# First projections through four PSUM banks, and exponentials scaled on GpSimd ahead of their turning

**Trace summary.** How to read it: one execution, slowest core, us unless ns; L and a number is a source line. 1 busy time by engine, 2 the same in 40 slices (tenths; PEclk the granted TensorE clock), 3 DMA queues, 4 the chain that set the end, 5 groups by cost and what they waited for, 6 DMA issues and landing times. The chain is left out here.

```text
span 2047.9 us, 50784 instructions
## 1 busy us (share of the span) xinstructions
PE 1742.7 (85%) x17080; PEld 1297.5 (63%) x17080; DVE 1358.1 (66%) x3682; ACT 1279.7 (62%) x5559; POOL 784.8 (38%) x811
## 2 busy tenths in 40 slices
PE   3689999999998798599999999998899229999980
PEld 2256666666666576156666666666577129999980
DVE  1278887888887577267777777776676606676661
ACT  0288888888888333277878787876455116666650
POOL 3233343433320366323222323220232177776426
PEclk9899999999999999599999999999899559999995
DMA  3000000000700000000000000000410023434332
GB/s 82 6 12 7 7 12 7 12 7 11 208 2 2 1 1 1 5 5 4 5 4 5 3 5 4 3 2 2 119 32 27 7 68 121 118 112 130 96 91 79
DMA packets 111278, 72.93 MB, mean 36 GB/s; under 512 B 18208, under 2 KB 104224, under 8 KB 111072
## 3 DMA queue, kind: packets, MB, share of 16 engines
q1 hardware_dynamic: 97552, 46.92, 8.1%
q0 software_dynamic: 9824, 21.78, 3.7%
q10 hardware_dynamic: 3696, 1.58, 0.3%
HBM read 36.68 MB, written 33.55 MB: 34 GB/s over the span
## 5 line engine op out<-in xcount | busy, mean ns | idle before, releaser
L504 ACT ACTIVATE a_e<-a_ps_s,a_nmax 128x128 f32<-128x128 f32 (+1 forms) x2048 | 678.6, 375 | 142.4 <-DVE a_nmax L613 142.1
L504 ACT ACTIVATION_READ_ACCUMULATOR a_e<-a_ps_s,a_nmax 128x1 f32 x2048 | 484.5, 237 | 0.0
L777 POOL COPY a_rden_wide<-a_rden 128x512 f32<-128x512 f32 x128 | 78.2, 611 | 769.5 <-DVE a_rden L633 769.5
L613 DVE TENSOR_REDUCE a_nmax<-a_ps_s 128x4 f32<-128x512 f32 (+1 forms) x512 | 283.7, 576 | 106.3 <-PE a_ps_s L381 106.3
L394 PEld LDWEIGHTS a_ps_t<-ident,a_e 128*128 128x128 f32 (+1 forms) x2048 | 237.8, 145 | 163.1 <-issue 81.2
L394 PE MATMUL a_ps_t<-ident,a_e 128*128 128x128 f32 (+1 forms) x2048 | 322.8, 280 | 11.6 <-ACT a_e L504 10.2
L1520 ACT ACTIVATE moe_h<-moe_ps_h,moe_w 128x128 f32<-128x128 f32 x640 | 182.5, 368 | 100.3 <-PE moe_ps_h L1474 98.0
L626 DVE COPY a_eT<-a_ps_t 77x512 f32<-77x512 f32 x256 | 174.1, 680 | 58.9 <-PE a_ps_t L394 57.1
L622 DVE TENSOR_TENSOR a_eT<-a_ps_t,later 128x512 f32<-128x512 f32 x256 | 174.8, 683 | 44.1 <-PE a_ps_t L394 43.2
L1474 PE MATMUL moe_ps_h<-moe_xT,moe_w 128*128 128x128 f32 x1280 | 171.3, 277 | 5.7 <-ACT moe_xT L1510 5.7
L1486 PE MATMUL moe_ps_y<-moe_w,moe_h 128*128 128x128 f32 x1280 | 170.0, 276 | 0.3 <-ACT moe_h L1520 0.3
(11 more groups left out here) (192 smaller groups left out, 2973.1 us busy)
## 6 DMA issues: line engine op xcount, KB each, us to landing
x_slots<-zeros SPq DMA_DIRECT2D x4, 2560.0 KB, 20.2
moe_x<-x_slots SPq DMA_DIRECT2D x160, 64.0 KB
y_slots<-moe_y SPq DMA_DIRECT2D x160, 64.0 KB
a_xin<-in_x SPq DMA_DIRECT2D x16, 256.0 KB, 2.9
a2m_xin<-in_x SPq DMA_DIRECT2D x16, 256.0 KB, 2.9
out<-xr POOLq DMA_DIRECT2D x8, 512.0 KB, 4.7
w<-in_W SPq DMA_DIRECT2D x1, 2048.0 KB, 8.7
w<-in_W SPq DMA_DIRECT2D x8, 256.0 KB, 4.5
```

The source lines that it names most:

```text
L504: last = nc.scalar.activation(e[:, j, b, :], ps_s[j][:, b * WIDE:b * WIDE + keys], ACT.Exp, bias=nmax[:, j, b:b + 1], accum_out=den[:, n % ...
L613: nc.vector.tensor_reduce(nmax[:, j, :], s, axis=AX.X, op=ALU.max, negate=True).then_inc(maxed, 1)
```

**Starting point.**

| what | value |
|---|---|
| time, median of 3 | 2048.9 us |
| profiled execution: time, span | 2049.6 us, 2047.9 us |
| busy, whole span: PE, DVE, ACT, POOL | 85%, 66%, 62%, 38% |
| steady second block (920 to 1380 us), busy of 460 us: PE, DVE, ACT, POOL | 456.25, 345.34, 362.78, 128.68 us |
| first exponential of two chunks in a row, second block | 937.98 and 946.56 us |
| scores of chunk 0: first block, second block | 84.63 us, 862.94 us |

**Computes.**

```python
xn = _ln(x, lnx_g, lnx_b); yn = _ln(y, lny_g, lny_b)
q = einsum('bsc,hcd->bhsd', xn, wq); k = einsum('btc,hcd->bhtd', yn, wk); v = einsum('btc,hcd->bhtd', yn, wv)
a = softmax(einsum('bhsd,bhtd->bhst', q, k) * D ** (-0.5), axis=-1)     # 16 heads, D = 32
if causal: a = a * mask                                                  # first block, after the softmax
o = einsum('bhst,bhtd->bhsd', a, v)
x_out = x + o.reshape(...) @ li1_w + li1_b
```

**Patch.** Three things. Group 0's pieces go through four banks in turn instead of one, the scores, maxima and exponentials of chunk 0 move in among them, and GpSimd does the second normalisation of groups 0 and 1 ahead of their residual additions. In the second block (SCALED) GpSimd multiplies each head's exponentials by their reciprocal sums before they are turned, the reciprocals are taken head by head, and the spreading, turning and copying of the reciprocals go; there two of a chunk's four turns follow the next scores. In the first block the reciprocals and their spreading change places with neighbours in their engines' order.

```diff
+        first_banks = [ps_p, ps_o, ps_t[0], ps_t[1]]
+        def bank_of(g, i):
+            return first_banks[i % len(first_banks)] if g == 0 else ps_p
+        FIRST = max(i for i, piece_ in enumerate(pieces) if piece_[2] in "qk" and piece_[3] == 0) + 1
...
             def piece(g, i):
-                eng_, n = taken(g, i - 1) if i else taken(g - 1, NP - 1)
-                if due(n):
+                bank = bank_of(g, i)
+                if g > 0:
+                    eng_, n = taken(g, i - 1) if i else taken(g - 1, NP - 1)
+                    pe.wait_ge(taken_sem[eng_], n)
+                elif i >= len(first_banks):
+                    eng_, n = taken(g, i - len(first_banks))
                     pe.wait_ge(taken_sem[eng_], n)
...
             def turn(n, j):
-                pe.wait_ge(exped, i + 1)
+                pe.wait_ge(e_scaled if SCALED else exped, i + 1)
...
+            def chunk_scaled(n):                       # TensorE
+                place(n, "A")
+                if n > 0:
+                    turn(n - 1, 2)
+                    turn(n - 1, 3)
+                if n > 1:
+                    values(n - 2)
+                place(n, "B")
+                turn(n, 0)
+                if n > HC:
+                    project_out(n - HC - 1)
+                place(n, "C")
+                turn(n, 1)
+                place(n, "D")
+                if n + 1 < CHUNKS:
+                    scores(n + 1)
...
-            for i in range(NP):
+            for i in range(FIRST):
                 piece(0, i)
             scores(0)
+            for i in range(FIRST, NP):
+                piece(0, i)
+            pe.wait_ge(taken_act, taken_per_group["act"])
+            pe.wait_ge(taken_dve, taken_per_group["dve"])
             for n in range(CHUNKS):
-                chunk(n)
...
-            for i in range(NP):                        # ScalarE
+            for i in range(FIRST):
                 take(0, i, 0)
-            for n in range(CHUNKS):
+            share = -(-(NP - FIRST) // HPC)
+            for j in range(HPC):
+                exps(0, j)
+                for i in range(FIRST + j * share, min(FIRST + (j + 1) * share, NP)):
+                    take(0, i, 0)
+            for where in "ABCD":
+                place(0, where)
+            for n in range(1, CHUNKS):
                 chunk(n)
...
+            def reciprocal(n, j):                      # VectorE
+                dve.wait_ge(exped, n * HPC + j + 1)
+                nc.vector.reciprocal(rden[n % 2][:, j, :], den[:, n % HC * HPC + j, :]).then_inc(recip, 1)
...
+                if SCALED:
+                    nc.vector.tensor_copy(oT[g % 2][:, c, :], ps_o[:, :]).then_inc(oT_done, 1)
...
+            def chunk_scaled(n):                       # VectorE
+                if n > 0:
+                    reciprocal(n - 1, 3)
+                    for j in range(3):
+                        maxima(n, j)
+                    take_turned(n - 1, 2)
+                    take_turned(n - 1, 3)
+                reciprocal(n, 0)
+                if n > 1:
+                    normalise(n - 2)
+                if n > 0:
+                    maxima(n, 3)
+                place(n, "B")
+                reciprocal(n, 1)
+                take_turned(n, 0)
+                if n > HC:
+                    residual(n - HC - 1)
+                reciprocal(n, 2)
...
+                take_turned(n, 1)
...
+                place(n, "D")
...
                 if g == 0:
+                    for j in range(HPC):
+                        maxima(0, j)
                     for i in range(NP):
                         take_v(0, i, 0)
...
+            def scale(n, j):                           # GpSimd
+                pool.wait_ge(recip, n * HPC + j + 1)
+                by = rden[n % 2][:, j, :].unsqueeze(2).to_broadcast([P, BG, keys])
+                nc.gpsimd.tensor_tensor(e[:, j, :, :], e[:, j, :, :], by, ALU.mult).then_inc(e_scaled, 1)
...
             def chunk(n):
-                if n > 0:
-                    spread(n - 1)
+                if SCALED and n > 0:
+                    scale(n - 1, 3)
                 if exists(g + 2):
                     if c == 1:
                         first(g + 2, g % 2)
                     elif c == 2:
                         residuals(g + 2)
                     elif c == 3:
                         second(g + 2, g % 2)
+                if n > 0 and not SCALED:
+                    spread(n - 1)
+                if SCALED:
+                    for j in range(3):
+                        scale(n, j)
...
             for g in range(2):
                 first(g, g)
+                second(g, g)
                 residuals(g)
-                second(g, g)
```

More of the change, by code:

```diff
@@ L220, in attention @@
     CHUNKS = G * HC
+    SCALED = not self_attn
     if self_attn:
@@ L275, in attention @@
         rden = [sb(f"rden{i}", [P, HPC, BG]) for i in range(2)]
-        rden_wide = sb("rden_wide", [P, BG, HPC, HEAD_D])
+        rden_wide = sb("rden_wide", [P, BG, HPC, HEAD_D]) if not SCALED else None
         eT = sb("eT", [keys, 2 * HPC, TOK])
-        norm = sb("norm", [P, TOK])
+        norm = sb("norm", [P, TOK]) if not SCALED else None
         oT = [sb(f"oT{i}", [P, HC, TOK]) for i in range(2)]
@@ L299, in attention @@
         recip, spread_out, rden_turned, norm_done = sem("recip"), sem("spread_out"), sem("rden_turned"), sem("norm_done")
+        e_scaled = sem("e_scaled")
         valued, oT_done, li1_done, xo_done = sem("valued"), sem("oT_done"), sem("li1_done"), sem("xo_done")
@@ L346, in piece @@
                     for b in range(BG):
-                        last = nc.tensor.transpose(ps_p[:, bcols(b)], z[:, b, :], w.ident[:, :])
+                        last = nc.tensor.transpose(bank[:, bcols(b)], z[:, b, :], w.ident[:, :])
                 elif what == "y":
@@ L351, in piece @@
                         pair = yn[:, 2 * b2:2 * b2 + 2, :].rearrange("t b c -> t (b c)")
-                        last = nc.tensor.transpose(ps_p[:, bcols(b2, keys)], pair, w.ident[0:keys, 0:keys])
+                        last = nc.tensor.transpose(bank[:, bcols(b2, keys)], pair, w.ident[0:keys, 0:keys])
                 elif what == "q":
@@ L355, in piece @@
                         pe.wait_ge(taken_act, taken(g, 0)[1])
-                    last = nc.tensor.matmul(ps_p[:, :], aw.wq[:, bcols(c)], zT[:, :], start=True, stop=True)
+                    last = nc.tensor.matmul(bank[:, :], aw.wq[:, bcols(c)], zT[:, :], start=True, stop=True)
                 elif what == "k":
@@ L359, in piece @@
                         pe.wait_ge(taken_act, taken(g, 1)[1])
-                    last = nc.tensor.matmul(ps_p[:, 0:BG * keys], aw.wk[:, bcols(c)], yT[:, :],
+                    last = nc.tensor.matmul(bank[:, 0:BG * keys], aw.wk[:, bcols(c)], yT[:, :],
                                             start=True, stop=True)
                 else:
-                    last = nc.tensor.matmul(ps_p[0:keys, :], yT[:, bcols(c, keys)], aw.wv[:, :],
+                    last = nc.tensor.matmul(bank[0:keys, :], yT[:, bcols(c, keys)], aw.wv[:, :],
                                             start=True, stop=True)
@@ L395, in turn, with sums_left @@
                 last.then_inc(turned, 1)
-            def turn_rden(n):
-                pe.wait_ge(spread_out, n + 1)
+            def sums_left(n):
                 if n > 0:
@@ L404, in turn_rden @@
                     pe.wait_ge(xo_done, n - HC + 1)
+            def turn_rden(n):
+                pe.wait_ge(spread_out, n + 1)
+                sums_left(n)
                 for b in range(BG):
@@ L415, in values @@
                     pe.wait_ge(taken_dve, (g + 1) * taken_per_group["dve"])
-                pe.wait_ge(norm_done, n + 1)
+                if SCALED:
+                    sums_left(n)
+                else:
+                    pe.wait_ge(norm_done, n + 1)
                 for b in range(BG):
@@ L458, in chunk @@
                     scores(n + 1)
-            for i in range(NP):
+            def chunk_scaled(n):
[15 more added lines that the diff above has]
+            for i in range(FIRST):
                 piece(0, i)
             scores(0)
+            for i in range(FIRST, NP):
+                piece(0, i)
+            pe.wait_ge(taken_act, taken_per_group["act"])
+            pe.wait_ge(taken_dve, taken_per_group["dve"])
             for n in range(CHUNKS):
-                chunk(n)
-            turn(CHUNKS - 1, HPC - 1)
+                if SCALED:
+                    chunk_scaled(n)
+                else:
+                    chunk(n)
+            if SCALED:
+                turn(CHUNKS - 1, 2)
+            turn(CHUNKS - 1, 3)
             values(CHUNKS - 2)
             project_out(CHUNKS - HC - 1)
-            turn_rden(CHUNKS - 1)
+            if not SCALED:
+                turn_rden(CHUNKS - 1)
             values(CHUNKS - 1)
@@ L478, in take @@
                     return
+                bank = bank_of(g, i)
```

(96 more changed lines are left out.)

**After the run.** Faster: a run takes 2.8% less time than it did.

The kernel takes 1991.57 us (median of 4 runs, 1990.9 to 1992.51) against 2049.18 us: the ratio is 0.9716, with a 95% interval of 0.9698 to 0.9733, so 57.6 us are gone.

| stretch | before, us | after, us | gained |
|---|---|---|---|
| first block, start to scores of chunk 1 | 103.81 | 85.28 | 18.5 |
| first block, chunk 1 to chunk 63 | 553.12 | 540.21 | 12.9 |
| chunk 63 to the second block's chunk 1 (network and fill) | 219.84 | 209.31 | 10.5 |
| second block, chunk 1 to chunk 63 | 536.77 | 522.09 | 14.7 |
| all that follows | | | 1.4 |

A forecast was written before the change was run, and what follows sets the result against it. It took one-bank projections waiting for evictions to bound the fills, and TensorE the steady chunks where it is last ready. 2048.9 - 15 (first fill) - 13 (second fill) - 15 (second block's chunks) = about 2006 us, range 1986 to 2031.

The forecast's parts named there:

- The change acts in two places: Whole kernel: the change acts only in the fill of each attention block and the steady chunks of the second block.
- The first fill, 15 us: First block's fill: four banks bring the last value eviction to 67 to 71 us, group 1 some 13 us earlier; saves 15 us.
- The second fill, 13 us: Second block's fill: same chain, last value eviction to y's turning, and y stops waiting for two residual additions; saves 13 us.
- The second block's chunks, 15 us at 0.25 a chunk: Second block's steady chunks: turning reciprocals (0.60 us) leaves TensorE, their copy ScalarE; 0.25 us a chunk over 60 chunks, 15 us.
- The way to end slower: Detour over VectorE and GpSimd delays turn 1 and scores 0.8 us in 60 chunks: about 2069 us; chance of slower 0.04.
- end well ahead: Second block's chunks: only turns 0 and 1 must precede the next scores, and their exponentials finish early enough; no size given.

**Why the prediction was right, and where it missed.**

The main cause of the 57.6 us is the fill of the two attention blocks, about half of them: with the new fill alone the kernel took 2017.81 us, 31.5 less than before, and with the projections through one bank again, all else new, it took 2018.83 us, 27.3 more than the changed kernel. The rest is two things of about equal size: the earlier reciprocals in the first block (13.7 us more with the old order put back) and the scaling on GpSimd in the second (11.1 us more with the second block unscaled). Added as they were measured the three make 56.3 us.

- *"The change acts in two places."* This is the step that failed. The prediction priced the fills and the second block's chunks and passed over the first block's chunks, where the change takes the reciprocals earlier on VectorE and moves their spreading on GpSimd. That is a third place, worth 12.9 us in the traces: 0.93 us in each group of four chunks. Before, GpSimd waited 5.46 us in a row for a late reciprocal, with the normalisation that z needs behind it in its queue, and TensorE then waited 1.16 us for z once a group. With the reciprocal taken early and the spreading left ahead of the normalisation the kernel still took 1990.28 us (one execution): an early reciprocal is enough. Whether moving the spreading alone would have been enough was not tried. The page of before has 769.5 us of idle GpSimd ahead of the spreading, over both blocks, and the sum had no term for it. The figure alone would not have given the price: in the second block the same early reciprocal, without the scaling, left a group at 35.14 us as before.
- *The first fill, 15 us.* Measured 18.5. The chain was right: last value eviction, group 1's statistics, the turning of its z. The eviction was put at 67 to 71 us and came at 65.72, since the pairs of projections went from 2.08 down to 1.02 us on the way; the sum had used 2.08 "or less". The last value eviction came 16.2 us earlier (the sum had about 13), and what follows it up to the scores of chunk 1 became 2.4 us shorter (the sum had 2).
- *The second fill, 13 us.* Measured 10.5 in the changed kernel. From the first turning of z to the last value eviction it took 24.1 us for 33.9, and from there to the turning of group 1's y 8.0 for 10.5, as was said. Missing from the sum was a cost of the scaling: the first turn of exponentials waited 2.51 us for a multiply queued behind two residual additions on GpSimd. With the second block unscaled this fill gained 13 us.
- *The second block's chunks, 15 us at 0.25 a chunk.* Measured 14.7: 0.29 a chunk in most groups (35.14 to 33.98 us), less two low-clock spells told of below. The spells took 3.3 us; without them it would be 18.0, so that the sum came so near is in part luck. The reason holds too: with four transposes of a constant put back ahead of the scores, 0.99 of the 1.16 us a group came back, nothing where the exponentials end last and 0.27 to 0.44 us in the other chunks. The multiplies take 0.70 us each (estimate 0.75). The Trainium skill, in "GPSIMD Engine Reference" (section 3.1, Elementwise), has GpSimd at about 2.6 cycles an element; at the 1.2 GHz that this page gives it, 308 elements would be 0.67 us by that estimate, and the trace is near it with a mean of 0.70.
- *The way to end slower*, the detour over VectorE and GpSimd making turn 1 and the scores late by 0.8 us a chunk, is there, but in one chunk of four, by 0.42 us and through turn 0: the chunk that turns z and y takes 9.02 us for 8.60. There turn 0 waits 0.62 us for its multiply, and the delay reaches the scores over q's projection and ScalarE. That exponentials 0 and 1 "end well ahead" did not keep turn 0 free of a wait: its reciprocal comes late in VectorE's queue.

The forecast of 2006 us lies 14.4 us above the time, and the unpriced 12.9 us are most of that. The errors of the two fills, 3.5 us too little and 2.5 too much, nearly cancel.

**What to carry to other kernels.**

A diff that says what it is for may also change the order of work elsewhere; every queue that it touches wants its own line in the sum, above all an in-order queue whose engine idles. An engine that is idle 60% of the time, as GpSimd was here, can hold up a chain if it idles in front of the wrong instruction: look at what stands behind the wait in its queue, not at its share. And when a chain of products, each waiting for its eviction, goes through one bank, further banks can pay twice, as in the first fill here: the waits of 0.78 us went, and the pairs came to run in 1.02 us in place of 2.08.

**What the runs showed of the hardware.**

TensorE's clock has a say in both fills and among the second block's steady chunks. In the second fill of the changed kernel it stays at 0.50 (1.2 GHz) although TensorE is busy for all of one stretch, 7.00 of 7.00 us; in the first fill a pair of 512-column products goes from 2.08 to 1.02 us between 58 and 60 us. (The profile reads 1.00 there on both sides, from 48 us on, so the level is taken from the durations: a pair takes 2.07 us at 0.50 in the second fill.) Among the steady chunks the clock falls in two places, and before the change it did not fall there (1.00, or 2.4 GHz, over 880 to 1410 us). These are windows of the changed kernel in its second fill, and then at the first of the two places (start and end, us, busy us of PE, PEld, DVE, ACT and POOL, granted clock, DMA share, GB/s):

```profile
805.00:812.00 7.00, 7.00 (x10) 2.00 (x8) 1.97 (x4) 3.24 (x16) 0.00 (x0) 0.50 0.00 0
```

```profile
860.00:867.00 7.00, 5.44 (x69) 3.49 (x68) 5.74 (x21) 6.81 (x37) 2.26 (x4) 1.00 0.00 0
867.00:872.00 5.00, 5.00 (x66) 3.53 (x64) 2.70 (x6) 3.78 (x22) 3.57 (x4) 0.66 0.01 3
872.00:880.00 8.00, 7.75 (x74) 4.54 (x66) 5.41 (x13) 3.35 (x21) 4.04 (x6) 1.00 0.01 2
```

Ahead of the fall TensorE was busy 5.44 of 7 us, having waited for a multiply, an eviction and the exponentials. The like stretches of the next two groups, busy 5.66 and 5.70 of 7 us, were not followed by a fall, so why it fell here is not shown. The chunk with the spell took 10.83 us where its like takes 9.20, and so did the other near 1210 us (10.87). Together that is 3.3 us of what the scaling had gained. With four transposes a chunk put back on TensorE ahead of the scores the clock stays at 1.00 over 872 to 1320 us. The Trainium skill, "TensorE: Matmul & The Clock Gate" (part 1), says that the slow clock is the default state, that activity releases it, and that the moment varies from run to run. The first half agrees with 0.50 at the start of the second fill, after TensorE had stood for 15.6 us. As to the moment, the scores of the first block's chunk 0 took 2.09 us in the changed kernel and 1.17 us in two kernels with the same first block, and those of chunk 1 started at 85.3, 83.8 and 83.5 us; how far one kernel varies from run to run these traces do not show.
